# Moving the next tile's token shift and first mixes into the recurrence, and its K and R projections further back

**Trace summary.** One profiled execution on the slowest core, in us unless ns is written; L12 is line 12 of the kernel. 1 busy time (PEld: TensorE's weight loads), 2 busy tenths in 40 slices (PEclk: granted clock), 3 DMA queues, 4 the chain that ended last, 5 costly groups with the idle time before them and its releaser, 6 DMA issues. The chain is left out here.

```text
span 988.8 us, 15141 instructions
## 1 busy us (share of the span) xinstructions
PE 888.9 (90%) x5888; PEld 611.0 (62%) x5888; DVE 645.3 (65%) x1151; ACT 310.2 (31%) x494; POOL 297.8 (30%) x196
## 2 busy tenths in 40 slices
PE   3985799999999999999999999999999999978567
PEld 2673487746876487746866477745866478635433
DVE  3337944888458854788478864788458874778330
ACT  2043214432244214332244214332144314332101
POOL 0425401542034321542035331452025431351000
PEclk9696699989999899989999899999999899989769
DMA  9300000000000003200012000000000000000000
GB/s 346 135 1 0 1 2 1 1 1 0 0 0 0 0 3 128 86 1 1 1 43 69 30 32 1 1 1 22 0 0 0 0 23 2 1 0 23 1 0 22
DMA packets 4932, 24.13 MB, mean 24 GB/s; under 512 B 592, under 2 KB 1232, under 8 KB 2704
## 3 DMA queue, kind: packets, MB, share of 16 engines
q1 hardware_dynamic: 4880, 23.41, 6.4%
HBM read 21.31 MB, written 2.10 MB: 24 GB/s over the span
## 5 line engine op out<-in xcount | busy, mean ns | idle before, releaser
L295 POOL TENSOR_TENSOR PR<-RB,KB 128x512 f32<-128x512 f32 x80 | 97.5, 1230 | 110.4 <-PE EX L643 62.3
L263 POOL TENSOR_TENSOR MX<-MX,XA 128x1024 f32<-128x1024 f32 x32 | 69.3, 2176 | 202.4 <-DVE MX L949 168.5
L289 POOL TENSOR_TENSOR PR<-RB,KB 128x512 f32<-128x512 f32 x16 | 37.7, 2379 | 125.0 <-DVE SQ L902 90.9
L643 PE MATMUL EX<-PR,CONST 64*64 64x512 f32 (+1 forms) x352 | 61.5, 624 | 15.0 <-issue 8.8
L1081 DVE TENSOR_TENSOR ST<-EX,CONST 128x512 f32<-128x512 f32 x64 | 41.9, 687 | 49.5 <-PE EX L655 49.2
L538 PE MATMUL PO<-Wfv,KT 128*128 128x512 f32 x128 | 72.4, 708 | 0.0
L578 PE MATMUL PM<-TH,MAA 32*128 32x256 f32 x192 | 60.6, 470 | 10.8 <-DVE MX L936 9.9
L997 DVE TENSOR_TENSOR QB<-EX,VB 128x512 f32<-128x512 f32 x56 | 38.6, 689 | 41.8 <-PE EX L643 41.7
L520 PE MATMUL PO<-MX,Wfk 128*128 128x256 f32 x256 | 62.0, 398 | 4.2 <-DVE MX L916 4.2
L520 PE MATMUL PT<-MX,Wk 128*128 128x256 f32 x256 | 64.6, 398 | 0.0
L529 PE MATMUL PO<-Wo,XM 128*128 128x512 f32 x128 | 59.4, 618 | 4.0 <-DVE XM L1125 4.0
(11 more groups left out here) (136 smaller groups left out, 1773.6 us busy)
## 6 DMA issues: line engine op xcount, KB each, us to landing
Wk<-squares SPq DMA_DIRECT2D x2, 1024.0 KB, 7.3
Wv<-squares SPq DMA_DIRECT2D x2, 1024.0 KB, 9.2
Wr<-squares SPq DMA_DIRECT2D x2, 1024.0 KB, 8.1
Wg<-squares SPq DMA_DIRECT2D x2, 1024.0 KB, 9.7
Wo<-squares SPq DMA_DIRECT2D x2, 1024.0 KB, 11.4
Wfk<-squares SPq DMA_DIRECT2D x2, 1024.0 KB, 12.2
Wfr<-squares SPq DMA_DIRECT2D x2, 1024.0 KB, 13.2
Wfv<-squares SPq DMA_DIRECT2D x2, 1024.0 KB, 14.3
```

Of the source, the lines that this page charges most:

```text
L263: nc.gpsimd.tensor_tensor(mx[:, :, :, :], mx[:, :, :, :], XA[:, :, :, 1:T + 1], ALU.add).then_inc(s["mixed"], 1)
L289: nc.gpsimd.tensor_tensor(o[:, :], RB[0][:, k0:k0 + nb], KB[0][:, k0:k0 + nb], ALU.mult).then_inc(s["product_ready"], 1)
L295: nc.gpsimd.tensor_tensor(o[:, :].rearrange("p (k t s) -> p k t s", t=h, s=h), r.unsqueeze(3).broadcast_to(shape), k.unsqueeze(2).broadcas ...
L643: last = nc.tensor.matmul(EX[h][to:to + 64, j * BT:j * BT + wide], heads, PR[BUFFER[PAIRS[p][h]]][rows, lo_col:lo_col + wide], start=True, ...
```

**Old kernel.**

| | before |
|---|---|
| time, median of three runs | 990.56 us |
| profiled execution, its own time | 990.62 us |
| span of the profile | 988.8 us |
| TensorE (PE) busy | 888.9 us, 90% |
| VectorE (DVE) busy | 645.3 us, 65% |
| ScalarE (ACT) busy | 310.2 us, 31% |
| GpSimd (POOL) busy | 297.8 us, 30% |
| mean granted TensorE clock | 0.932 |
| K projection, matmuls of 8 tiles (PT<-MX,Wk, x256) | 64.6 us |

**Computes.**

```python
xa = ln(x)
sx = shifted(xa) - xa                                # token shift
t  = tanh((xa + sx * maa_x) @ maa_w1)                # first mix layer ("hidden"), 5 x 32 columns
m  = einsum('blfd,fdc->blfc', t, maa_w2)             # second mix layer, one per W, K, V, R, G
xw, xk, xv, xr, xg = (xa + sx * (maa[j] + m[j]))     # the five mixed inputs
w = exp(-exp(time_decay + tanh(xw @ td_w1) @ td_w2)) # decay
r, k, v, g = xr @ Wr.T, xk @ Wk.T, xv @ Wv.T, silu(xg @ Wg.T)
def step(s, (k, v, w, r)):                           # per head, over the 512 tokens
    a = k[:, None] * v[None, :]
    return a + w[:, None] * s, r @ (u * a + s)
y  = groupnorm(scan(step)) * g
x1 = x + y @ Wo.T
xc = ln(x1); xk2, xr2 = xc + shift(xc) * fk, xc + shift(xc) * fr
out = x1 + sigmoid(xr2 @ Wfr.T) * (square(relu(xk2 @ Wfk.T)) @ Wfv.T)
```

**Patch.** In a pass, the shift, hidden layer and the mixes of W and K are made for tile m in the recurrence of n, in place of for tile p at the end of the pass. On VectorE the shift follows the fourth of the sixteen masks, and the scalings of W, K and V follow masks 12, 14 and 16. On TensorE the three groups of the K projection leave the recurrence, and K is projected whole behind it; V is split around the output projection, and R is projected whole behind the turn of the second layer norm. All seven levels of decay products and the first scaling of K are made behind the gate. GpSimd makes its five mix additions in one row. The core of the diff:

```diff
-        ADD_W_AT = 16
-        MIX_AFTER_MASK = {9: F_V}
+        MIX_AFTER_MASK = {11: F_W, 13: F_K, 15: F_V}
...
 # GpSimd, tile
-                    for f in (F_V, F_R, F_G):
+                    for f in range(NF):
                         add_mix(m, f)
...
-                if lp is not None:
-                    add_mix(p, F_K)
 # ScalarE, tile
                 for j in range(1, len(ORDER)):
+                    if nxt and j == 3:
+                        hidden_tanh(m)
                     take_kt(n, j)
...
-                    take_k(m)
                 act.wait_ge(s["gcentred"], n + 1)
...
-                    take_decay(m, ln)
+                    take_k(m)
...
 # TensorE
-            def key_columns(m, l, groups):
-                pe.wait_ge(s["kt_copied"], m * 2 * len(ORDER))
-                project(m, l, F_K, "Wk", PT, "k_ready", groups)
+            def key(m, l):
+                pe.wait_ge(s["dhid_tanh"], m + 1)
+                project(m, l, F_K, "Wk", PT, "k_ready")
 # TensorE, tile, recurrence
-                    mix(m, F_V)
+                    hidden(m, ln)
                 ...
                 state_products(n, (10, 11))
                 turn_k(n, 3)
-                    decay_hidden(m)
+                    mix(m, F_W)
                 apply(n, (10, 11))
                 state_products(n, (12, 13))
-                    key_columns(m, ln, (0,))
+                    mix(m, F_K)
                 state_products(n, (14, 15))
                 apply(n, (12, 13))
-                    key_columns(m, ln, (1,))
+                    decay_hidden(m)
+                    mix(m, F_V)
                 apply(n, (14, 15))
-                    key_columns(m, ln, (2,))
...
                     mix_r_g(m, 0)
-                    project(m, ln, F_K, "Wk", PT, "k_ready", range(NKEY, G))
+                    key(m, ln)
+                pe.wait_ge(s["gnormed"], n + 1)
+                (turn of the normed heads, gback)
                     decay(m)
                     project(m, ln, F_V, "Wv", PT, "v_ready", HALVES[0])
                     mix_r_g(m, 1)
-                    project(m, ln, F_V, "Wv", PT, "v_ready", HALVES[1])
-                (turn of the normed heads, gback)
-                    project(m, ln, F_R, "Wr", PM, "r_ready", HALVES[0])
                 by_rows(PO, XM, W["Wo"], s["wo_ready"])
-                    project(m, ln, F_R, "Wr", PM, "r_ready", HALVES[1])
+                    project(m, ln, F_V, "Wv", PT, "v_ready", HALVES[1])
                 turn_c(n)
+                    project(m, ln, F_R, "Wr", PM, "r_ready")
                     project(m, ln, F_G, "Wg", PT, "g_ready", HALVES[0])
 # TensorE, tile, end of the pass
-                    hidden(p, lp)
                     sum_pairs(m, 4, 5)
-                        mix(p, F_W)
+                wfv_part(n, 0, 0)
                     sum_pairs(m, 5, 6)
-                        mix(p, F_K)
-                wfv_part(n, 0, 0)
+                wfv_part(n, 0, 1)
                     sum_pairs(m, 6, 7)
-                wfv_part(n, 0, 1)
                     turn_first_k(m)
+                wfv_part(n, 1, 0)
                     sum_pairs(m, 7, 8)
-                wfv_part(n, 1, 0)
                 wfv_part(n, 1, 1)
 # VectorE
+            def scale_key(i):
+                wr = pairs(wt(i))[1]
+                return nc.vector.tensor_tensor(halves(KB[(i + 1) % 3][:, :], 1 << i)[0], halves(KB[i % 3][:, :], 1 << i)[0],
+                                               wr.unsqueeze(2).broadcast_to([P, U >> (i + 1), 1 << i]), ALU.mult)
+            def scale_weights(n):
+                dve.wait_ge(s["decay_done"], n + 1)
+                for i in range(LEVELS):
+                    wl, wr = pairs(wt(i))
+                    chain(nc.vector.tensor_tensor(wt(i + 1), wl, wr, ALU.mult))
+                dve.wait_ge(s["k_copied"], n + 1)
+                step(scale_key(0))
             def scale_level(n, i):
...
-                nc.vector.tensor_tensor(wt(i + 1), wl, wr, ALU.mult).then_inc(s["scaled"], 1)
 # VectorE, tile
+                    if nxt and t == QUADS - 1:
+                        difference_a(m, ln)
                     if nxt and t in MIX_AFTER_MASK:
                         scale_mix(m, ln, MIX_AFTER_MASK[t])
...
                 (gate, s["gated"])
+                    scale_weights(m)
...
-                    scale_level(m, 0)
                 (XC weighted, difference, toward FK)
+                toward(XC, MX[1], l, V_FR, s["fr_in"])
+                    scale_level(m, 0)
                     scale_level(m, 1)
                     first_pairs(m, ln, 0, 1)
-                toward(XC, MX[1], l, V_FR, s["fr_in"])
                     first_pairs(m, ln, 1, 3)
-                    dve.wait_ge(s["fk_ready"], n + 1)
-                    difference_a(p, lp)
...
-                    scale_mix(p, lp, F_W)
                 use_pairs(m, 5, 6)
-                    scale_mix(p, lp, F_K)
                 scale_level(m, 4)
```

More of the change, by code:

```diff
@@ L30 @@
 ORDER = [PAIR_LEVELS, LEVELS, 5, 6]
-VEC_FIRST, VEC_LAYER, VEC_TILE = 66, 12, 74
+VEC_FIRST, VEC_LAYER, VEC_TILE = 57, 12, 74
 XT = B * E
@@ L161, in build @@
         AHEAD = 12
-        ADD_W_AT = 16
-        MIX_AFTER_MASK = {9: F_V}
+        MIX_AFTER_MASK = {11: F_W, 13: F_K, 15: F_V}
         MIX_DONE = {F_W: 2, F_K: 4, F_V: 6, F_R: 9, F_G: 10}
-        NKEY = 3
         PR += [flat(XM)[:, h * BANK:(h + 1) * BANK] for h in range(2)]
@@ L297, in products, with last_products @@
                                                 ALU.mult).then_inc(s["product_ready"], 1)
-            def last_products(m, p, lp):
-                products(m, True, AHEAD, ADD_W_AT)
-                if lp is not None:
-                    add_mix(p, F_W)
-                products(m, True, ADD_W_AT, NCH)
+            def last_products(m):
+                products(m, True, AHEAD, NCH)
                 pool.wait_ge(s["scaled"], (m + 1) * LEVELS)
@@ L318, in tile @@
                     first_products(m, True, 0, AHEAD, p + 1 if lp is not None else m + 1)
-                    last_products(m, p, lp)
+                    last_products(m)
                 pool.wait_ge(s["ffn_gated"], (n + 1) * B)
@@ L328, in _ @@
             first_products(0, False, 0, AHEAD)
-            last_products(0, 1, 0)
-            add_mix(1, F_K)
+            last_products(0)
             tiles(pool, tile)
@@ L365, in decay_hidden_tanh @@
                 act.wait_ge(s["dhid_ready"], m + 1)
-                nc.scalar.activation(DTH[:, :], PM[:, 0:T], ACT.Tanh).then_inc(s["dhid_tanh"], 1)
+                nc.scalar.activation(DTH[:, :], PT[:, 0:T], ACT.Tanh).then_inc(s["dhid_tanh"], 1)
             def take_k(m):
@@ L444, in tile @@
                     decay_hidden_tanh(m)
-                if nxt:
-                    take_k(m)
                 act.wait_ge(s["gcentred"], n + 1)
@@ L460, in tile @@
                 if nxt:
+                    take_decay(m, ln)
+                deviations(n + 3, 0, 2 * B if lp is not None else B)
+                if nxt:
                     take_v(m)
-                deviations(n + 3, 0, 2 * B if lp is not None else B)
+                weight_c(n, l)
                 if nxt:
@@ L465, in tile @@
                     copy_halves(m, 0)
-                weight_c(n, l)
                 if nxt:
@@ L485, in tile @@
                     copy_halves(m, 3)
-                if lp is not None:
-                    hidden_tanh(p)
             act.wait_ge(s["const_loaded"], 32)
@@ L507, in _ @@
             copy_halves(0, 3)
-            hidden_tanh(1)
             tiles(act, tile)
@@ L597, in decay_hidden @@
                 pe.wait_ge(s["mixed"], m * NF + F_W + 1)
-                pe.wait_ge(s["mix_scaled"], m * 2 * NF + 2 * F_V + 1)
                 x = MX[MXBUF[F_W]]
@@ L601, in decay_hidden @@
                     for b in range(B):
-                        last = nc.tensor.matmul(PM[b * DD:(b + 1) * DD, 0:T], DEC1[:, g, :], x[:, g, b, :], start=(g == 0), stop=(g == G - 1))
+                        last = nc.tensor.matmul(PT[b * DD:(b + 1) * DD, 0:T], DEC1[:, g, :], x[:, g, b, :], start=(g == 0), stop=(g == G - 1))
                 last.then_inc(s["dhid_ready"], 1)
@@ L695, in tile @@
                 nxt = ln is not None
[L697 to L700, removed]
+                pe.wait_ge(s["fr_gate"], n)
                 pe.wait_ge(s["kt_copied"], n * 2 * len(ORDER) + 2)
@@ L765, in tile @@
                 if nxt:
-                    pe.wait_ge(s["decay_done"], m + 1)
-                    project(m, ln, F_R, "Wr", PM, "r_ready", HALVES[0])
+                    decay(m)
+                    pe.wait_ge(s["k_copied"], m + 1)
+                    project(m, ln, F_V, "Wv", PT, "v_ready", HALVES[0])
+                    mix_r_g(m, 1)
                 pe.wait_ge(s["gated"], n + 1)
@@ L776, in tile @@
                 if nxt:
+                    pe.wait_ge(s["decay_done"], m + 1)
+                    project(m, ln, F_R, "Wr", PM, "r_ready")
```

(53 more changed lines are left out.)

**Estimate beforehand.** TensorE was taken to bound most of a tile, VectorE only the pair stage. Terms of -6.2 + 6 + 2.3, about +2 us for each of seven tiles, somewhat less with filler, led to 1001 us, range 983 to 1015.

**Effect.** Run time went up by 5.4%.

The kernel after the change takes 1044.99 us (median of four runs, 1041.97 to 1047.84); the kernel before takes 990.58 us beside it. The ratio is 1.0545, with a 95% interval of 1.0504 to 1.0586. The range of the prediction ended at 1015 us. The profiled execution took 1047.84 us, with a span of 1046.0 us and a mean granted clock of 0.921 (0.932 before). TensorE's busy time is about the same, 893.2 us against 888.9 us, with the same 5888 matmuls: no work was added on it, and the time went into waits and into matmuls at a lower clock.

A forecast was written before the change was run, and what follows sets the result against it.

The forecast's parts named there:

- content is conserved: Whole tile: TensorE work taken out of the pair stage reappears outside it, where the parts grow by about 6 us.
- The decay products behind the gate: Behind the gate on VectorE: the decay products go into VectorE idle time there, counted as zero.
- R late, but ahead of the first pair sum: Before the pair stage: R comes late but still ahead of the first pair sum, counted as zero.
- The pair stage: Stage paced by VectorE: losing two mixes' scaling, decay products and a VectorE gap makes it 6.2 us shorter.
- The parts outside: Outside the pair stage: hidden layer, two mixes and three K groups now cost TensorE time, growth about 6 us.
- The shift in the recurrence: Recurrence: the shift between VectorE's fourth and fifth mask makes TensorE wait about 2.3 us for state products.
- The way to a faster kernel: Pair stage at full clock, 9 to 10 us shorter, shift beside state products: 1.5 us a tile, 980 us; faster 0.29.

**Why the prediction was wrong.**

The direction, slower, was right, but the time lay 44 us above the forecast of 1001 us and 30 us above the range, since the largest term was missing. The direction was luck: without that term the measured parts of a tile cancel, as the end of this part shows.

**The main cause: a late producer blocked the gate through VectorE's program order.** The gate is the product of the normed heads with G, on VectorE, which the output projection on TensorE needs. The change put the second half of the mixes of R and G on TensorE behind the turn (transpose) of the normed heads, the decay and the first half of V. VectorE's program has the scaling of that half ahead of the gate. So VectorE stood idle 7.3 us for it, although ScalarE had the gate's input ready at 640.14 us, and the gate started at 645.55. It then took 2.6 us in place of 1.2, beside a GpSimd addition. TensorE had nothing else to do and waited 4.3 us, and the output projection that followed ran at a mean granted clock of 0.75 and took 9.4 us in place of 7.0. That is 6.7 us in this tile. Over the whole run the waits for the gate grew by 33.7 us (4.0 to 37.7) and the projection's busy time by 14.9 us (59.4 to 74.3), 48.6 us of the 57.2 us between the two profiled executions. Moving that half of the mixes forward again, one line, gave 999.4 us in place of 1045.0: 45.6 of the 54.4 us of loss. That line also takes the GpSimd addition off the gate, which by itself is worth 10 us.

The step of the prediction that failed is the one that took the parts outside the pair stage to grow by TensorE's moved work alone, about 6 us, since "content is conserved". It never asked when the mixes of R and G would be made and which VectorE instruction stands behind them. The term for that wait and the slow clock after it was left at nothing, and measured 6.7 us a tile.

The Trainium skill, in "PSUM — Partial Sum Buffer", section "Engine vs sequencer instructions", states that VectorE's queue is a strict FIFO. The trace agrees: 7.29 us of idle time at the scaling, with the gate's input there for the last 3.8 of them.

**The decay products behind the gate, counted as zero.** In the kernel as changed that held. With the GpSimd additions for R and G held until after the gate, and nothing else changed, the products met both additions and took 772 ns each in place of 520, and the kernel still became 10 us faster (1034.6 us); TensorE's wait behind them, ahead of the turn of the second layer norm, stayed at 10.9 us. It is not zero once the gate is early and the mixes are left late. With the gate put first on VectorE the kernel took 1034.6 us too: the seven products took 5.6 us beside two GpSimd additions, the sums on X came late and TensorE waited 3.5 us at the second layer norm instead. With the additions held until the products were done as well, it was 1004.4 us, and a product took 309 ns in place of 717.

**R late, but ahead of the first pair sum, counted as zero.** This held: R's copy out of PSUM ended at 671.24 us and the first pair sum began at 677.90, with TensorE busy on G and a transpose up to it.

**The pair stage, forecast 6.2 us shorter: 4.6 us measured** (46.6 to 42.0). The mechanism was right: VectorE's busy time there fell from 39.85 to 30.62 us, and the granted clock rose from 0.93 to 1.00. The term was too large. TensorE is busy only 36.1 of 42.0 us. Of the idle time ahead of its pair sums there, 0.8 us wait for VectorE's use of an earlier sum, and for 4.0 us the profile names no cause.

**The parts outside, forecast to grow by about 6 us of TensorE work: 4.9 us measured**, all of it behind the recurrence, as forecast (37.3 to 42.2 us without the wait and the slow clock). By the rows that the prediction used, two of three mixes in 7.0 us are 4.7 us, and 7.2 with the hidden layer, not 6; at full clock two mixes took 4.0 us in the kernel after.

**The shift in the recurrence, forecast to make TensorE wait 2.3 us: nothing measured**, 28.3 us before and after. This was a misreading of the code: the shift was taken to follow the fourth mask, and the text ahead of the prediction says so too, but it follows the eighth. In the trace it starts at 605.62 us, behind the masks that the next state products need, and runs while TensorE makes those products.

Without the missing term the sum is -4.6 + 4.9, about zero a tile, and the kernel with the mixes moved forward shows just that: 112.3 us for a tile in an execution as fast as the kernel before (990.7 us). Its median is 9 us above the kernel before all the same, with runs from 990.7 to 1003.6 us. The longer an execution took, the lower was its mean granted clock (0.953, 0.947, 0.945 and 0.942, from the fastest to the slowest); why the clock differed between them is not shown.

The way to a faster kernel that the prediction named, a pair stage 9 to 10 us shorter, did not come: the clock did return to full there, but the stage stopped at 42.0 us. By its own terms (9 to 10 less, 6 more) that way comes to 3 to 4 us a tile, and not to the 1.5 us from which the prediction had its 980 us.

**What to carry to other kernels.**

When a diff moves a producer on one engine, list the consumers of it on the others, and what stands behind them in their queues; a permutation that leaves each engine's work the same can still block a critical instruction behind an uncritical one. Price a wait of TensorE with the slow work after it: here 4.3 us of waiting came with 2.4 us more in the projection that followed. And when one blocked instruction is moved aside, look at what the blocker now stands in front of: swapping gate and scalings only moved the wait to the next layer norm.

**What the runs showed of the hardware.**

A VectorE operation on two SBUF operands and a GpSimd addition did not share but took turns. In the kernel after, the first of two additions ran from 644.92 to 647.09 us (2.17 us). The gate started at 645.55 and ended at 648.18, 1.1 us behind the addition, close to its own 1.23 us; the second addition, from 647.05, took 3.15 us, about 1 us more than the first. In the run with the mixes moved forward the first addition ran from 605.93 to 608.10 and the gate started at 607.97, just as it ended: the gate took 1.23 us, and the second addition, from 608.06, again took 1 us more, 3.17. The Trainium skill, in "SBUF — State Buffer", section "Who interferes with whom", says that a VectorE instruction with two SBUF inputs contends with a GpSimd instruction that reads SBUF, that the lock is exclusive, and that the order of issue decides who blocks; both cases come out that way.

TensorE's granted clock in the kernel after was 1.00 in the first 2 us of the 4.3 us wait (643.9 to 645.9), 0.50 from 646.9 to 652.2 and 1.00 again from 653.2. These are its two levels, full speed (2.4 GHz) and half (1.2 GHz), so the 9.4 us of the projection are a mix of both: of its matmuls the median took 0.59 us and the longest 1.22. With most waits cut to 2.9 us (25.8 us over eight tiles, with the additions held until after the gate) the projection was as slow, 755 ns a matmul in place of 746. With the mixes moved forward only two tiles have a wait, and the mean was 609 ns. One of those two, of 2.90 us, was followed by a projection of 7.13 us at full clock, so a wait of this length cost the clock in one kernel and not in the other; what decided it is not shown.
